# Local attention's softmax: per-head exponentials from PSUM, with the maximum as bias and the sum by accumulator

**Trace summary.** One profiled execution on the slowest core, in us unless ns is written; L12 is line 12 of the kernel. 1 busy time (PEld: TensorE's weight loads), 2 busy tenths in 40 slices (PEclk: granted clock), 3 DMA queues, 4 the chain that ended last, 5 costly groups with the idle time before them and its releaser, 6 DMA issues.

```text
span 5608.6 us, 159967 instructions
## 1 busy us (share of the span) xinstructions
PE 4427.5 (79%) x63963; PEld 2703.2 (48%) x63995; DVE 3740.2 (67%) x7060; ACT 2313.1 (41%) x4021; POOL 3151.8 (56%) x2614
## 2 busy tenths in 40 slices
PE   4555688888888888888844555699899899899898
PEld 1222256555555556555521111466566566566565
DVE  3444577776767767776744545587787777777775
ACT  1112344444444444544511222355545545545544
POOL 1000187777777777777710000677777777777774
PEclk7666799999999999999966666899999999999999
DMA  3111011101101111011111011011111111110110
GB/s 69 18 18 17 7 29 26 46 26 36 40 25 43 32 36 36 25 46 29 36 29 22 12 15 18 24 29 47 29 40 38 27 47 31 37 40 25 39 30 24
DMA packets 144466, 173.72 MB, mean 31 GB/s; under 512 B 40322, under 2 KB 90366, under 8 KB 142302
## 3 DMA queue, kind: packets, MB, share of 16 engines
q1 hardware_dynamic: 143838, 163.88, 12.0%
HBM read 54.35 MB, written 8.78 MB: 11 GB/s over the span
## 4 chain that ended last, share of the span: by engine, by line
PE 50%; DVE 20%; issue 12%; ACT 6%; POOL 5%; DMA 4%; SPq 2%; DVEq 0%; ACTq 0%; POOLq 0%
PE R L841 7%; PE M L929 6%; PE S L886 6%; PE R L965 4%; PE M L909 4%; PE M L745 3%; POOL SY L1210 3%; PE M L948 2%; PE R L768 2%; DVE ROTB L594 2%; DVE ROTB L600 2%; PE R L915 2%; DVE MXA L475 2%; PE S L881 2%; PE S L758 2%
## 5 line engine op out<-in xcount | busy, mean ns | idle before, releaser
L1195 POOL TENSOR_TENSOR QN<-ROTB 128x512 f32<-128x512 f32 x768 | 974.2, 1271 | 954.1 <-DVE ROTB L600 944.8
L1210 POOL TENSOR_TENSOR SY<-SV,NHALF 128x16 f32<-128x16 f32 x384 | 1125.3, 2930 | 32.0
L1163 POOL TENSOR_TENSOR TAB<-CON,QSC 128x256 f32<-128x256 f32 x198 | 143.9, 728 | 1334.2 <-DVE Y L332 1334.2
L841 PE MATMUL R<-W,XS 128*128 (+1 forms) x1536 | 809.8, 646 | 38.2 <-issue 18.7
L1075 ACT ACTIVATE ROTB<-R 128x512 f32<-128x512 f32 x768 | 435.9, 591 | 929.9 <-PE R L841 928.9
L1216 POOL TENSOR_TENSOR QN<-QN,SY 128x512 f32<-128x512 f32 x768 | 792.7, 1053 | 30.1
L588 DVE TENSOR_REDUCE SS<-ROTB 128x8 f32<-128x512 f32 x768 | 522.3, 680 | 249.8 <-ACT ROTB L1075 241.3
L1085 ACT ACTIVATE PB<-PB 128x512 f32<-128x512 f32 x384 | 241.7, 629 | 874.5 <-DVE PB L623 874.5
L886 PE MATMUL S<-KT,QT 64*32 64x64 f32 x24576 | 488.1, 232 | 68.1 <-issue 68.1
L1049 ACT ACTIVATE VT<-R 128x1024 f32<-128x1024 f32 x256 | 247.2, 1022 | 712.6 <-PE R L768 712.3
L594 DVE TENSOR_TENSOR ROTB<-R,TAB 128x512 f32<-128x512 f32 x768 | 522.7, 681 | 3.5 <-POOL QN L1195 3.5
(11 more groups left out here) (161 smaller groups left out, 7254.6 us busy)
## 6 DMA issues: line engine op xcount, KB each, us to landing
VT<-VT SPq DMA_DIRECT2D x960, 64.0 KB
VT<-VT SPq DMA_DIRECT2D x192, 192.0 KB
W<-in_L_ffn_Wqkv_dram SPq DMA_DIRECT2D x12, 1536.0 KB, 6.6
WO<-in_L_ffn_Wo_dram SPq DMA_DIRECT2D x12, 512.0 KB, 4.3
WO<-in_L_ffn_Wo_dram SPq DMA_DIRECT2D x24, 256.0 KB, 5.3
scr_parts<-GG SPq DMA_DIRECT2D x8, 768.0 KB, 3.7
VT<-scr_parts SPq DMA_DIRECT2D x48, 128.0 KB
W<-in_L_ffn_W_dram SPq DMA_DIRECT2D x12, 341.0 KB, 2.9
```

Of the source, the lines that this page charges most:

```text
L841: ten.matmul(QBK[j % 2], XS[:, 128 * m:128 * m + 128], W[:, (step // B) % 2, T * j:T * j + T], start=True, stop=True).then_inc(qk_mm, 1)
L1195: gp.tensor_tensor(out=QN[:, j, :], in0=T1[:, j % 2, :], in1=T2[:, j % 2, :], op=ALU.add)\
L1210: gp.tensor_tensor(out=SY[:, h0:h0 + 16], in0=SV[:, h0:h0 + 16], in1=NHALF[:, :], op=ALU.pow).then_inc(ss_root, 1)
```

**Starting point.**

| what | value |
|---|---|
| time, median of 3 | 5596.47 us (5589.92 to 5596.96) |
| profiled execution | 5610.39 us, span 5608.6 us |
| TensorE matmul busy | 4427.5 us, 79% |
| VectorE busy | 3740.2 us, 67%, 7060 instructions |
| ScalarE busy | 2313.1 us, 41%, 4021 instructions |
| GpSimd busy | 3151.8 us, 56% |
| chain that ended last | PE 50%, DVE 20%, issue 12%, ACT 6%, POOL 5% |

**Reference program.**

```python
sim = jnp.einsum('bhwie,bhwje->bhwij', bq, bk2) * QK_SCALE
sim = jnp.where(mask, -jnp.finfo(sim.dtype).max, sim)
attn = jax.nn.softmax(sim, -1)                # over 64 keys
out = jnp.einsum('bhwij,bhwje->bhwie', attn, bv2)
```

**Modification.** VectorE writes the negated maxima and does no subtraction and no sum. ScalarE takes, for each of the 8 heads of a bank, the exponential straight from the 64 score columns in PSUM, with the head's negated maximum as bias by partition, and gives the row sum by its accumulator output into SMS. The two semaphores between the old pieces are gone, and the waits that freed the score banks and the buffers now stand on the exponentials.

```diff
                             for sl in range(2):
                                 dve.wait_ge(s_mm, 2 * G - 1 + sl)
                                 sc = SB[sl][:, :].rearrange("p (h k) -> p h k", k=LD)
-                                vec.tensor_reduce(out=MXS[:, sl, :], in_=sc, op=ALU.max, axis=AX)\
+                                dve.wait_ge(exp_done, seen(2 * (G - 1) - 1 + sl))
+                                vec.tensor_reduce(out=MXS[:, sl, :], in_=sc, op=ALU.max, axis=AX, negate=True)\
                                    .then_inc(max_done, 1)
-                                dve.wait_ge(max_done, 2 * G - 1 + sl)
-                                dve.wait_ge(d_mm, seen(2 * (G - 1)))
-                                vec.tensor_tensor(out=PB[:, :, sl, :], in0=sc,
-                                                  in1=MXS[:, sl, :].unsqueeze(2).broadcast_to([128, HP, LD]),
-                                                  op=ALU.subtract).then_inc(sub_done, 1)
                         if cur:
                             chunk(2)
                             chunk(3)
                         if has_prev:
-                            for sl in range(2):
-                                dve.wait_ge(exp_done, 2 * G - 1 + sl)
-                                vec.reduce_sum(SMS[:, sl, :], PB[:, :, sl, :], axis=AX).then_inc(sum_done, 1)
-                            dve.wait_ge(sum_done, 2 * G)
+                            dve.wait_ge(exp_done, 2 * G)
                             dve.wait_ge(on_ready, seen(2 * (G - 1)))
                             vec.reciprocal(RSS[:, :, :], SMS[:, :, :]).then_inc(rs_done, 1)
...
                                 if j == 0 and has_prev:
-                                    pe.wait_ge(sub_done, 2 * G)
+                                    pe.wait_ge(exp_done, 2 * G)
...
                             for sl in range(2):
-                                act.wait_ge(sub_done, 2 * G - 1 + sl)
-                                sca.activation(PB[:, :, sl, :], PB[:, :, sl, :], ACT.Exp).then_inc(exp_done, 1)
+                                act.wait_ge(d_mm, seen(2 * (G - 1)))
+                                act.wait_ge(rs_done, seen(G - 1))
+                                act.wait_ge(max_done, 2 * G - 1 + sl)
+                                for hp in range(HP):
+                                    last = sca.activation(PB[:, hp, sl, :], SB[sl][:, LD * hp:LD * hp + LD], ACT.Exp,
+                                                          bias=MXS[:, sl, hp:hp + 1],
+                                                          accum_out=SMS[:, sl, hp:hp + 1])
+                                last.then_inc(exp_done, 1)
```

More of the change, by code:

```diff
@@ L260, in hybrid_kernel @@
         max_done = sem("max_done")
-        sub_done = sem("sub_done")
         exp_done = sem("exp_done")
-        sum_done = sem("sum_done")
         rs_done = sem("rs_done")
```

**Estimate beforehand.** Bound taken as mostly TensorE in blocks n = 0, 1, 2, and VectorE, ScalarE and GpSimd in n = 3. Lateness of 2.24 us there over 48 steps adds 108 us, other blocks nothing: 5700 us, range 5580 to 5830.

**After the run.** Slower: a run takes 6.6% more time than it did.

The changed kernel takes 5963.8 us (median of 4, 5951.23 to 5972.47): slower, ratio 1.0656 with a 95% interval of 1.0634 to 1.0678. The profiled execution has a span of 5960.0 us.

A forecast was written before the change was run, and what follows sets the result against it.

The forecast's parts named there:

- Price of a head: Sixteen 64-column exponentials on ScalarE per block: about 245 ns plus 0.05 us for the accumulator, 0.30 us each, 4.8 us together.
- Block n = 3: Chain leaves TensorE here; 4.8 us of exponentials against 2.56 us available make the square 2.24 us late, 108 us over 48 steps.
- The other blocks: Blocks n = 0, 1 and 2: TensorE has projections to do while ScalarE works, so nothing was counted.
- VectorE's relief: Per block VectorE loses two 0.70 us subtractions, on the chain in n = 3, and row sums of 1.27 us together, off it.
- The other side: ScalarE overlaps exponentials, accumulator free: at 0.10 us each block n = 3 gains 1 us, about 5550 us; chance of faster 0.19.

**Why the prediction had the direction and missed the size.**

A step of the stacks is four blocks, n = 0 to 3, and there are 48 steps. The change was predicted to cost some 108 us, and it cost 367 us.

The main cause: ScalarE's work between the scores and everything behind it grew from two exponentials to sixteen with sixteen reads of the accumulator, and ScalarE works in order. Behind them stand the squares that VectorE's rotation waits for and the copies of the values that free TensorE's banks. From the first maximum of a block to the first of these squares it took on average 1.10, 2.09, 1.72 and 2.06 us longer in blocks n = 0 to 3, and every block lost time: 1.34, 1.77, 2.37 and 1.68 us. Putting 2.07 us of idle copies behind the exponentials of the old kernel, and changing nothing else, gave the same ratio (1.0654, against 1.0656 for the change).

- **Price of a head.** The prediction allowed 0.30 us for a 64-column exponential with its sum, one of sixteen in a block. The trace has 0.29 us (16 in 4.63 us). The sum held by luck, as two errors cancelled: the prediction took 0.245 us for the exponential and 0.05 us for the accumulator, for which it had no row. Without the accumulator a head took 0.197 us, so the accumulator's read costs 0.093 us.
- **Block n = 3.** The prediction said that the square behind the exponentials would be 2.24 us late there and that this would go on through rotation and GpSimd, 108 us in 48 steps. After the first maximum the square came 2.05 us later, the chain of the changed kernel goes on from it through rotation and GpSimd, and with the new form in block n = 3 alone the kernel lost 99 us (ratio 1.0177). That held.
- **The other blocks: the step that failed.** The prediction counted nothing in blocks n = 0, 1 and 2, because TensorE has projections to do while ScalarE works. With the new form in these three blocks alone the kernel lost 236 us (ratio 1.0422). TensorE's projections did leave room, but too little: in the old kernel the second exponential ended on average 1.74, 1.09 and 1.14 us before TensorE came to transpose it in blocks n = 0, 1 and 2. In a block n = 1 value projection, transposes and output projection had followed each other without a gap; after the change TensorE waited 0.82 us for the exponentials and 0.37 us for the copy of the values, which ScalarE makes only behind the exponentials and two squares and without which the bank for the next matmul isn't free. On average these waits were 0.24, 0.91 and 0.44 us for the exponentials and 0.29, 0.36 and 0.82 us for the copies in blocks n = 0, 1 and 2, and at most 0.04 us before. Block n = 0 had more room than lateness on average and still lost 1.34 us, of which about 0.7 us are longer matmuls. The chain of waits of the old kernel showed TensorE here, and the prediction took that for room without a size; it tells only who came last, not by how much. The prediction's 2.24 us of lateness was near the mark in blocks n = 1 and 3; the term of nothing for three blocks of four is what it missed by.
- **VectorE's relief.** The prediction held the row sums for work off the chain. No run shows a gain from the 513 us less of VectorE's busy time: with the sums put back on VectorE and the accumulator left out, the kernel was 4.4% faster than the changed one (5698.9 against 5963.8 us).
- **The clock** was not in the prediction. TensorE's mean granted clock fell from 0.882 to 0.861, and a matmul of the feed-forward gate took 808 instead of 698 ns on average. Of the 7.16 us that a step lost, 3.9 us are longer idle time of TensorE and 3.3 us are longer matmuls. With idle matmuls in the gaps the gate matmuls came back to 669 ns, at a clock of 0.888, and the kernel to a ratio of 1.0554: some 57 us of the 367 net of what the idle matmuls themselves delayed.
- **The other side** that the prediction named, overlapping exponentials at 0.10 us each, didn't come about: they do overlap (351 ns long, 197 ns apart without the accumulator), but 0.16 us was needed to break even in block n = 3, and with the accumulator the pace is 0.29 us.

What stays open: why some 32 us of the loss appear only when all four blocks have the new form, and how much of the loss is the clock's.

**What to carry to other kernels.**

An engine that works in order passes its lateness to whatever stands behind in its queue: before work is moved to it, ask for each block what is next in that queue, who waits for it, and how much earlier it was done than needed. A chain that runs through another engine shows no spare time; slack has to be read from two timelines side by side, as the time between the end of the work on one engine and the first want of its result on the other: here 1.2 us in a block n = 1, against some 2 us of lateness. A reduction folded into many narrow instructions pays per instruction; here sixteen of 64 columns with accumulator took 4.63 us where two of 512 columns took 1.26 us.

**What the runs showed of the hardware.**

The accumulator output is an instruction of its own on ScalarE: ACTIVATION_READ_ACCUMULATOR, with rows of 190 to 300 ns that overlap the exponentials, and 93 ns in the pace of a head. In one run of sixteen heads the rows of the exponentials grow from 0.31 to 0.40 us while the starts stay 0.29 us apart, so the busy sum of these two groups (911.5 + 737.9 us) counts time twice; sixteen heads in 4.63 us in 192 blocks are 889 us. Without the accumulator the rows grow too, from 0.31 to 0.42 us in one run of sixteen, with the starts 0.2 us apart.

The Trainium skill, page "ScalarE: Activation LUTs", section "What ACT_TABLE_LOAD costs", gives about 280 ns plus 0.833 ns a column for an activation with its bias by pointer, 333 ns for 64 columns as an estimate from that page; the trace without the accumulator has 351 ns. The same section lets such instructions overlap by about 93 ns, which would put them about 240 ns apart, an estimate from that page; here they were 197 ns apart, and the measurement decides.
